# Quantile graph layer on Trainium2: VectorE finishes all gather matrices before the 14-wire sort, ScalarE builds five more of them

## The diff under test

VectorE makes its four unplace matrices ahead of the first sort, and the gather matrices of every group ahead of the sort of class 0; it then sorts the classes 2 and 1 one after the other and not together. ScalarE makes the last two matrices of group 4 and the last three of group 6 as well, moves its first two unplace matrices from ahead of the first bank copy to behind the copy of group 3, and makes seven diagonal matrices for class 1, which TensorE now sums in place of GpSimd. The end of the program on TensorE and ScalarE is no longer interleaved between classes: each class goes through sum, both layers, the three parts and the unplacement before the next begins (1 and 5 still overlap).

```diff
@@ -107,7 +107,7 @@
 
     GROUPS = [(3, 0, 4), (4, 0, 3), (0, 0, 7), (0, 7, 14), (2, 0, 3), (2, 3, 5), (1, 0, 7), (5, 0, 2)]
     EARLY = 2
-    SUMMED_BY_POOL = [3, 4, 1]
+    SUMMED_BY_POOL = [3, 4]
     UNPLACE_BY_SCALAR = [4, 5, 1, 2]
     UNPLACE_BY_VECTOR = [0, 3, 6, 7]
     HOT_BUFFERS, HOT_COLS = 4, 7
@@ -128,7 +128,7 @@
         pe_cols += [(k, t, s) for s in range(s0, s1) for t in range(nt)]
     NPE = len(pe_cols)
     assert NPE == sum(nt * slots for _, nt, slots in CLASSES)
-    SCALAR_HOT_GROUP, VECTOR_HOTS = 1, 5
+    SCALAR_HOTS = {1: 3, 4: 2, 6: 3}
     ROWS = 4
 
 
@@ -180,7 +180,7 @@
         x_own = sb("x_own", [P, T, C], FP32)
         key_row = sb("key_row", [P, NPE, P], FP16)
         off_place = sb("off_place", [P, N], FP16)
-        off_key = sb("off_key", [P, T - VECTOR_HOTS, group_cols[SCALAR_HOT_GROUP][1] * P], FP16)
+        off_key = sb("off_key", [P, 3 * HOT_COLS * P], FP16)
         gather_hot = sb("gather_hot", [P, 2 * T * HOT_COLS * P], FP16)
         place_row = sb("place_row", [P, N], FP16)
         off_row = [off_place, sb("off_row", [P, N], FP16)]
@@ -455,9 +455,10 @@
 
 
         VECTOR_HOT_GROUPS = list(range(len(GROUPS)))
+        scalar_hots_before = {g: sum(n for h, n in SCALAR_HOTS.items() if h < g) for g in SCALAR_HOTS}
         hots_through, at = {}, 0
         for g in VECTOR_HOT_GROUPS:
-            at += VECTOR_HOTS if g == SCALAR_HOT_GROUP else T
+            at += T - SCALAR_HOTS.get(g, 0)
             hots_through[g] = at
 
         diag_at, at = {}, 0
@@ -748,6 +749,9 @@
 
             def unplace_tile(r):
 
+                if r == UNPLACE_BY_VECTOR[0]:
+                    dve.wait_ge(top_moved, 2)
+                    dve.wait_ge(rows_out, EARLY_ROWS + T // ROWS)
                 note(nc.vector.tensor_scalar(unplace[:, r, :], place_row[:, :], place_key[:, r:r + 1], None,
                                              ALU.is_equal), unplace_ready)
 
@@ -1112,17 +1116,18 @@
             gather_hot_through(EARLY - 1)
             mark_present()
             count_present()
+            for r in UNPLACE_BY_VECTOR:
+                unplace_tile(r)
             sort_together([(3, 0)], {0: [quantile_places], 1: [rank_distances]})
             gather_hot_through(2)
             rank_weights()
-            sort_together([(4, 0)], {turn: [next_gather_hot, next_gather_hot] for turn in range(3)})
-            gather_hot_through(4)
+            sort_together([(4, 0)])
+            gather_hot_through(5)
             read_flags()
-            sort_together([(0, 0)], {1: [decide], **{turn: [next_gather_hot] for turn in range(2, 10)}})
             gather_hot_through(VECTOR_HOT_GROUPS[-1])
-            for r in UNPLACE_BY_VECTOR:
-                unplace_tile(r)
-            sort_together([(2, 0), (1, 0)])
+            sort_together([(0, 0)], {1: [decide]})
+            sort_together([(2, 0)])
+            sort_together([(1, 0)])
             sort_together([(5, 0)])
             finish()
             with dve.If(general_taken(dve) > 0):
@@ -1183,20 +1188,25 @@
                     last = act.activation(wires(k)[:, slots, :, :], own_ps[stage][:, r0:r0 + nt, :], ACT.Copy)
                 last.then_inc(own_wired, 1)
 
-            def scalar_gather_hot():
-
-                a, n = group_cols[SCALAR_HOT_GROUP]
+            def scalar_gather_hot(g):
+
+                a, n = group_cols[g]
                 keys = key_row[:, a:a + n, :].rearrange("p n m -> p (n m)")
-                act.wait_ge(rows_out, rows_through[SCALAR_HOT_GROUP])
-                for i, t in enumerate(range(VECTOR_HOTS, T)):
-                    act.activation(off_key[:, i, :], keys, ACT.Abs, bias=node_key[:, t:t + 1],
+                act.wait_ge(rows_out, rows_through[g])
+                if g >= HOT_BUFFERS:
+                    act.wait_ge(gathered_sum, g - HOT_BUFFERS + 1)
+                done = 1 + scalar_hots_before[g]
+                act.wait_ge(scalar_hot_ready, done)
+                ts = range(T - SCALAR_HOTS[g], T)
+                for i, t in enumerate(ts):
+                    act.activation(off_key[:, i * n * P:(i + 1) * n * P], keys, ACT.Abs, bias=node_key[:, t:t + 1],
                                    scale=-1.0).then_inc(off_ready, 1)
-                for i, t in enumerate(range(VECTOR_HOTS, T)):
-                    act.wait_ge(off_ready, 1 + i + 1)
-                    act.activation(hot_buffers[SCALAR_HOT_GROUP][:, t, 0:n * P], off_key[:, i, :], ACT.Relu, bias=ones_f[:, 0:1],
-                                   scale=-1.0).then_inc(scalar_hot_ready, 1)
-
-            scalar_gather_hot()
+                for i, t in enumerate(ts):
+                    act.wait_ge(off_ready, done + i + 1)
+                    act.activation(hot_buffers[g % HOT_BUFFERS][:, t, 0:n * P], off_key[:, i * n * P:(i + 1) * n * P],
+                                   ACT.Relu, bias=ones_f[:, 0:1], scale=-1.0).then_inc(scalar_hot_ready, 1)
+
+            scalar_gather_hot(1)
             take_own(0)
 
             def take_gathered(g):
@@ -1259,7 +1269,6 @@
                 act.activation(h1_sb[:, r0 * P:(r0 + nt) * P], hid_ps[nth[k] % 2][:, 0:nt * P], ACT.Relu,
                                bias=b1s[:, 0:1]).then_inc(hidden_out, 1)
 
-            unplace_tiles(0)
             act.wait_ge(kept_ready, 1)
             take_gathered(0)
             late = EARLY_ROWS + T // ROWS
@@ -1275,47 +1284,42 @@
             take_own(1)
             rows(late + 5, len(ROW_BANKS))
             act.wait_ge(weights_ready, 1)
+            scalar_gather_hot(4)
             take_gathered(2)
+            scalar_gather_hot(6)
             take_gathered(3)
+            unplace_tiles(0)
             weight_matrices(0)
             take_gathered(4)
-            unplace_tiles(2)
             act.wait_ge(weights_in, 64)
             sums_of(3)
+            unplace_tiles(2)
+            sums_of(4)
             take_gathered(5)
             weight_matrices(2)
-            sums_of(4)
             take_gathered(6)
             hidden_of(3)
             hidden_of(4)
+            weight_matrices(1)
             take_gathered(7)
             weight_matrices(5)
-            take_part(3, 0)
-            take_part(4, 0)
-            sums_of(0)
-            take_part(3, 1)
-            take_part(4, 1)
-            hidden_of(0)
-            take_part(3, 2)
-            take_part(4, 2)
-            sums_of(2)
-            take_part(0, 0)
-            take_part(0, 1)
-            hidden_of(2)
-            take_part(0, 2)
+            for q in range(3):
+                take_part(3, q)
+                take_part(4, q)
+            for k in (0, 2):
+                sums_of(k)
+                hidden_of(k)
+                for q in range(3):
+                    take_part(k, q)
             sums_of(1)
-            take_part(2, 0)
-            take_part(2, 1)
             hidden_of(1)
-            take_part(2, 2)
+            take_part(1, 0)
             sums_of(5)
-            take_part(1, 0)
+            take_part(1, 1)
             hidden_of(5)
-            take_part(1, 1)
-            take_part(5, 0)
             take_part(1, 2)
-            take_part(5, 1)
-            take_part(5, 2)
+            for q in range(3):
+                take_part(5, q)
             with act.If(general_taken(act) > 0):
                 act.wait_ge(all_stored, 1)
                 act.wait_ge(g_hT_ready, 1)
@@ -1429,8 +1433,8 @@
                 if g >= len(GATHER_BANKS):
                     pe.wait_ge(evacuated[g - len(GATHER_BANKS)], 1)
                 for t in range(T):
-                    if g == SCALAR_HOT_GROUP and t >= VECTOR_HOTS:
-                        pe.wait_ge(scalar_hot_ready, 1 + t - VECTOR_HOTS + 1)
+                    if t >= T - SCALAR_HOTS.get(g, 0):
+                        pe.wait_ge(scalar_hot_ready, 1 + scalar_hots_before[g] + t - (T - SCALAR_HOTS[g]) + 1)
                     else:
                         before = max([0] + [hots_through[h] for h in VECTOR_HOT_GROUPS if h < g])
                         pe.wait_ge(gather_hot_ready, before + t + 1)
@@ -1588,35 +1592,29 @@
             gather(7)
             last_layer(3)
             last_layer(4)
-            sum_class(0)
-            subtract_part(3, 0)
-            subtract_part(4, 0)
-            hidden_layer(0)
-            subtract_part(3, 1)
-            subtract_part(4, 1)
-            sum_class(2)
-            last_layer(0)
+            for q in range(2):
+                subtract_part(3, q)
+                subtract_part(4, q)
             unplace_class(3)
             unplace_class(4)
-            subtract_part(0, 0)
-            hidden_layer(2)
-            subtract_part(0, 1)
+            for k in (0, 2):
+                sum_class(k)
+                hidden_layer(k)
+                last_layer(k)
+                for q in range(2):
+                    subtract_part(k, q)
+                unplace_class(k)
             sum_class(1)
-            last_layer(2)
-            unplace_class(0)
```

(15 more changed lines are left out.)

## The program it belongs to

```python
h = maximum(layernorm(x), 0)
adj_d = dilate(adj, mask)                  # drops neighbours of nodes with over 10
# per node and channel, over the neighbours j with adj_d[i, j] > 0:
sv = sort(vals); m = valid.sum(-1)
for tau, wt in zip([0.25, 0.5, 0.75], [0.25, 0.5, 0.25]):
    pos = clip(tau * (m - 1), 0); lo, hi = floor(pos), ceil(pos); frac = pos - lo
    agg += wt * (sv[lo] * (1 - frac) + sv[hi] * frac)
y = relu((h + agg) @ W1 + b1) @ W2 + b2
out = x + y * mask
```

## Where the time went without the edit

| | before |
|---|---|
| time, median of 3 | 115.56 us (115.42 to 115.72) |
| profiled execution | 115.33 us, span 113.6 us on its slowest core |
| PE / DVE / ACT / POOL busy | 75% / 66% / 51% / 23% of the span |
| chain that ended last | PE 50%, DVE 14%, ACT 14%, DMA 11% |

### Profiler output for the unedited kernel

The page is one execution under the profiler, slowest core; times in us unless marked ns, Lnnn a source line. Parts: engine busy times, 40 slices in busy tenths (PEclk is TensorE's granted clock), DMA queues, the critical chain, the costliest instruction groups (busy, mean ns, idle before and its releaser), DMA issues.

```text
span 113.6 us, 4115 instructions; the slowest of 8 cores (111.6 to 113.6 us)
## 1 busy us (share of the span) xinstructions
PE 85.3 (75%) x1731; PEld 70.2 (62%) x1731; DVE 75.0 (66%) x288; ACT 57.8 (51%) x141; POOL 25.8 (23%) x87
## 2 busy tenths in 40 slices
PE   0001956968999979899999955578999999998600
PEld 0000321545558979899999945458988899677500
DVE  1591297799078997699999749999989940000200
ACT  5044588307169999998313979005745122443100
POOL 7992980700000000004792000000000083000000
PEclk9999996799599999999999996555999999999985
DMA  2969996000000000000000000000000000000030
GB/s 79 197 163 320 330 356 245 1 0 0 6 0 0 6 6 9 0 6 0 9 6 6 0 6 0 0 0 6 0 6 0 0 6 0 0 6 0 0 96 13
DMA packets 2269, 5.34 MB, mean 47 GB/s; under 512 B 648, under 2 KB 968, under 8 KB 2248
## 3 DMA queue, kind: packets, MB, share of 16 engines
q1 hardware_dynamic: 2248, 5.05, 14.8%
HBM read 4.52 MB, written 0.52 MB: 44 GB/s over the span
## 4 chain that ended last, share of the span: by engine, by line
PE 50%; DVE 14%; ACT 14%; DMA 11%; SPq 3%; issue 3%
PE ps L1439 19%; DMA adj_in_sb<-in_adj 11%; PE ps L1531 5%; PE ps L1468 5%; PE ps L1361 4%; DVE arena L932 4%; DVE arena L939 3%; PE ps L1499 3%; PE ps L1479 2%; ACT off_key L1192 2%; PE ps L1421 2%; SPq L490 2%; ACT arena L1211 2%; DVE gather_hot L776 2%; PE ps L1375 2%
## 5 line engine op out<-in xcount | busy, mean ns | idle before, releaser
L1439 PE MATMUL ps<-h_parts,gather_hot 128*128 128x64 bf16 x480 | 18.0, 201 | 5.0 <-DVE gather_hot L776 4.9
L1439 PEld LDWEIGHTS ps<-h_parts,gather_hot 128*128 128x128 f16 x480 | 16.5, 103 | 6.3 <-DVE gather_hot L776 4.6
L630 POOL TENSOR_TENSOR weighed<-arena,wgt 128x64 f32<-128x64 f32 (+1 forms) x15 | 5.7, 411 | 61.5 <-DVE arena L939 31.3
L1439 PE MATMUL ps<-h_parts,adj_in_sb 128*128 128x64 bf16 x552 | 17.9, 195 | 0.0
L1439 PEld LDWEIGHTS ps<-h_parts,adj_in_sb 128*128 128x128 f16 x552 | 17.4, 100 | 0.3 <-issue 0.3
L932 DVE TENSOR_TENSOR arena<-arena 128x256 f32<-128x256 f32 (+5 forms) x45 | 14.1, 334 | 2.1 <-ACT arena L1211 1.5
L939 DVE TENSOR_TENSOR arena<-arena 128x256 f32<-128x256 f32 (+5 forms) x42 | 13.8, 343 | 0.0
L1135 ACT ACTIVATE signs<-adj_in_sb,below 128x1024 f16<-128x1024 f32 x8 | 9.2, 1148 | 8.5 <-DMA adj_in_sb<-in_adj 8.4
L776 DVE TENSOR_SCALAR gather_hot<-key_row,node_key 128x512 f16<-128x512 f16 (+1 forms) x29 | 10.6, 406 | 3.1 <-ACT key_row L1160 3.1
L1336 PE MATMUL ps<-key_rows,ones_h 2*128 2x512 f16 x4 | 1.9, 483 | 13.2 <-ACT signs L1135 13.2
L776 DVE TENSOR_SCALAR adj_in_sb<-key_row,node_key 128x896 f16<-128x896 f16 (+1 forms) x32 | 11.5, 423 | 0.0
(11 more groups left out here) (197 smaller groups left out, 157.5 us busy)
## 6 DMA issues: line engine op xcount, KB each, us to landing
adj_in_sb<-in_adj SPq DMA_DIRECT2D x8, 512.0 KB, 11.2
x_sb<-in_x SPq DMA_DIRECT2D x1, 256.0 KB, 3.2
table<-h_sb SPq DMA_DIRECT2D x1, 256.0 KB, 7.8
out<-yb SPq DMA_DIRECT2D x2, 128.0 KB, 2.9
w1s<-in_L_gnn_W SPq DMA_DIRECT2D x1, 32.0 KB
w2s<-in_L_gnn_W SPq DMA_DIRECT2D x1, 32.0 KB
mask<-in_nodemask SPq DMA_DIRECT2D x1, 1.0 KB, 6.5
b_rows<-in_L_gnn_b SPq DMA_DIRECT2D x1, 0.8 KB
```

The lines of the kernel that those rows point to most:

```text
L630: pool.tensor_tensor(weighed[:, i, 0:nt, :], G[:, where[i], :, :], wgt[:, r0:r0 + nt, i:i + 1].to_broadcast([P, nt, C]), ALU.mult).then_in ...
L1439: last = nc.tensor.matmul(gathered_ps[bank_of[g]][:, j, :], hot[:, t, j * P:(j + 1) * P], h_parts[:, t, part, :], start=(t, j, part) == (0 ...
```

## Measured

The kernel now needs 11.3% more time.

| | before | after |
|---|---|---|
| time | 115.64 us (115.42 to 115.84) | 128.95 us (128.09 to 129.29) |
| ratio | | 1.1127 (1.1064 to 1.1189) |
| span of the slowest core | 113.6 us | 127.2 us |
| PE / ACT busy | 85.3 / 57.8 us | 93.8 / 68.7 us |

A forecast was written before the change was run, and what follows sets the result against it. VectorE, then TensorE, bound the kernel before; ScalarE's backlog was to take back the gathers' gain. The last unplacement moves from 106.73 to 112.8 us (6.1 more), plus 1.3 for the clock: 123.0 us predicted, between 118.5 and 127.0.

The forecast's parts named there:

- TensorE, fed too slowly by VectorE between 66.8 and 77.1 us before, will run its gathers densely: Gathers ahead of the end: with every matrix made before the sort, group 6 ends near 74 us, against 83.5.
- ScalarE has 31 us of work from 54.5 us on, and takes the first part near 85.5: ScalarE ahead of the end: 31 us of queued work delays the first part to near 85.5 us, only 1.5 us earlier.
- From there the classes go one by one, 23.8 us from the sum of class 0 to the last unplacement: End: class 0 takes 7.0 us, class 2 8.6, 1 with 5 8.2; last unplacement near 112.8 us, not 106.73.
- The count of six handovers per class: Class-by-class end: TensorE idles 0.3 to 0.5 us at each handover, six per class.
- The waits also drop the clock, worth 1.3 us: Class-by-class end: TensorE's waits lower its clock as in the first stretch, adding 1.3 us.
- The rival in which the kernel gets faster (ScalarE keeps up, 114.0 us): End: unplacement ends at 81 us, the last one near 105.2, kernel 114.0 us; chance 0.07 for faster by over 0.3%.

## Afterwards

### Why the prediction was right in direction and wrong in size

**The main cause.** The kernel is slower because its end was rewritten class by class. With that order alone put into the kernel before, it took 129.38 us against 115.50; with the interleaved order put back into the changed kernel, and all else left changed, it took 114.40 us, 1.1% less than before (ratio 0.9841 to 0.9934). Everything else in the change together is a gain of 1.1 us.

**Two parts of the loss.** The end, from the first part that ScalarE takes to the last unplacement, was 19.7 us before and is 38.0 after on the slowest core, 18.3 more. TensorE's idle time in it rose from 1.4 to 7.9 us (19.70 less 18.28, and 38.00 less 30.14), and its busy time by 11.9 us. With products of no use put into its waits, and the same order (the run with filled waits), the granted clock of this stretch went from 0.68 to 1.00, its length from 38.0 to 29.5 us and the kernel from 128.95 to 122.71: so at least 8.5 us of the 18.3 are the clock. On the six cores whose end took only 35.6 to 36.2 us it is 6.1 to 6.7. Another 1.7 us of TensorE's work are the 14 products of class 1, that GpSimd had summed before and that were 1.69 us at the full clock. The rest, up to 8.1 us, are handovers between TensorE and ScalarE. The division is not sharp, since the added products may lengthen a handover a little: by the busy time, of which 10.2 us of the 11.9 are not class 1's, the clock would be worth up to 10.2 us and the handovers the 6.4 us of added idle time (an estimate).

**TensorE, fed too slowly by VectorE between 66.8 and 77.1 us before, will run its gathers densely: right.** Times of the changed kernel's core are set beside those of before with 1.95 us added, as its unchanged beginning was that much shorter. The products of group 6 end at 72.0 us after, so at 74.0 on the time of before's core, where the prediction had 74 and the kernel before 83.5.

**ScalarE has 31 us of work from 54.5 us on, and takes the first part near 85.5: right within 1.4 us.** On the same time it worked without a gap from 54.4 to 84.1 us. So of the 9.5 us that the gathers gained, 2.9 were left at the start of the end (3.7 to 4.1 set beside six of the other cores of before). That backlog limited the gain; it made no loss, as the 114.40 us with the backlog and the interleaved end show.

**From there the classes go one by one, 23.8 us from the sum of class 0 to the last unplacement: nearly right, for the full clock.** In the run with filled waits, at the granted clock of 1.00, these were 25.9 us (87.8 to 113.7): 7.2 for class 0 (7.0 forecast), 8.8 for class 2 (8.6), and 9.9 for 1 and 5 (8.2, which was 1.7 too short). The count of six handovers per class was one too high for classes 0 and 2: in the changed kernel TensorE waits five times in each, 0.3 to 0.6 us at a time.

**The waits also drop the clock, worth 1.3 us: this is the step that failed.** In the changed kernel the same three stretches were 7.9, 11.8 and 12.9 us, 32.6 together, at granted clocks of 0.89, 0.67 and 0.63; the unplacement of classes 3 and 4 ahead of them took 4.00 us for 72 products where the kernel before needed 2.26. The term was worked out from no row and was small enough for one slow start of the end, but the clock fell again and again: in every class there is a chain of waits of 0.3 to 0.7 us with a product or two of 0.2 to 0.7 us between them, and the dense products behind it ran wholly or partly at 1.2 GHz. Worth at least 8.5 us by the run with filled waits, the term was too small by at least 7.2 on the slowest core (on the six better cores by 4.8 to 5.4, which is still the largest miss of the sum). With the 2.1 us by which the three class stretches were short (1.7 of them for classes 1 and 5), less 1.4 for the earlier first part, that makes 7.9 us: the last unplacement was forecast for 112.8 and 1.3, so 114.1 us, and began at 122.1 on the time of before's core (120.16 and 1.95). The forecast of the whole time missed by 6.0 us only, and the difference is luck: the slowest core of before was the one with the latest beginning (`lists` at 43.78 us, on the other seven at 41.4 to 42.4), while the slowest core after began 1.95 us earlier and was slowest for the clock in its end.

The Trainium skill says of the clock, on its page "TensorE: Matmul & The Clock Gate", Part 1: "the default state is throttled, and activity releases the throttle." The run with filled waits agrees: only TensorE's activity was raised, and the granted clock of the end rose from 0.68 to 1.00.

**The rival in which the kernel gets faster (ScalarE keeps up, 114.0 us): fell.** With five gather matrices taken from ScalarE the kernel still took 125.90 us: ScalarE took the first part only 2.9 us earlier, and the end was 37.8 us long as before that edit. (The rival's own terms, an unplacement that ends at 81 and 23.8 us behind it, give 104.8 and not the 105.2 us it used; nothing hangs on the 0.4.) The 114.40 us came from the other side, with the backlog kept and the order of the end put back.

**Where the rest of the gain went.** With the interleaved end put back the kernel gains 1.1 us although the end starts 2.9 us earlier, because the end then takes 22.5 us in place of 19.7. One reason is the 14 products of class 1 that TensorE now makes, 1.69 us. The other is the clock: the first 8.6 us of the end have a clock of 0.73, behind two waits for ScalarE of 2.56 and 1.23 us, and class 0's 24 products, which begin just ahead of the end, take 5.25 us there and 2.78 at the full clock. The cores of that run agree: the end took 20.6 to 21.4 us on the four at 0.95 or 0.96, and 22.2 to 22.6 on the four at 0.89 to 0.91. All of this is read from the rows; neither reason was tried by itself.

### What to carry to other kernels

Interleave independent chains on the engine that ends the program: when each step hands over between two engines, running one chain to its end before the next exposes each handover once per step and chain, and on TensorE the gaps then slow the dense work between them too. Price a change that opens such gaps with all of TensorE's work in the stretch at the lower clock as the bad case, and not with one slow start: here the busy time of the same products went from 18.3 us to 27.8 on the worst core and 25.0 to 25.4 on the others. When a change has several parts, put each one back by itself before judging the others; here one reordering hid a small gain of the rest.

### What the runs showed of the hardware

- Short gaps are enough for the low clock. With the class-by-class order alone, TensorE waited 8.0 of 35.8 us, never more than 0.7 us at a time, and the granted clock of the stretch was 0.68 (0.76 or 0.77 on the other seven cores); with 1.4 us of idle time in 19.7 it had been 1.00.
- A TensorE kept busy with products of no use finished the same chain sooner: 29.5 us in place of 38.0, with 68 such products in the stretch and 52 just ahead of it.
- Where the clock falls and rises again, cores with the same work drift apart. The end of the changed kernel took 35.6 to 38.0 us over the eight cores of one run; at the full clock the eight agreed within 0.05 us, in the kernel before (19.7 us) as in the run with filled waits (29.5 us).
- With all eight cores gathering at once, TensorE busy for 19.9 of 20.0 us on each of them (44 to 64 us of the changed kernel), the granted clock stayed at 1.00 on all.
